# A gated unit's loop written out, with state norm and x transposes around it, and three moves in a scan layer

## The edit

The loop of the gated unit is written out chunk by chunk on TensorE, ScalarE and VectorE. The transposes of a chunk's state stand in the next chunk's second unit (into PSUM bank 3), the addition to X too; spread and scaling of the first two quarters of X stand in the last two chunks, with two of the four diagonal blocks (`diagonal_back`) and with ScalarE's Sqrt between its sigmoids. The transposes of the first two quarters of x come right behind the unit, and the adjacency product of chunk 0 goes quarter by quarter. H1 moves off the unit's buffers; a column of ones that now shares room with it is set later. In layer 3 the spread of C for the next step of VectorE is issued ahead of `add_up`; the norm of the next chunk's state is made on ScalarE at n = 15 of the chunk before (for chunks 2 and 3), its transposes at n = 0, its spread of values at n = 14; and for chunks 1 to 3 the skip term u * D_skip is a copy on ScalarE in place of two products with a diagonal matrix.

```diff
-        H1, AHT = SC[:, 0:N], SC[:, N:2 * N]
+        H1, AHT = SC[:, 9 * CH:9 * CH + N], SC[:, N:2 * N]
...
+        def spread_after(k):
+            if on_pool(k):
+                return None
+            own = [i for i in range(k + 1, STEPS) if not on_pool(i)]
+            return own[0] if own and spreads(own[0]) else None
...
         def later_pool(pool):
-            pool.wait_ge(x_ready, 4)
-            nc.gpsimd.memset(x2[:, :, P], 1.0).then_inc(ones_col, 1)
...
+            pool.wait_ge(l1_mm, 4)
+            nc.gpsimd.memset(x2[:, :, P], 1.0).then_inc(ones_col, 1)
...
-            with act.Fori(0, NCH) as c:
+            def squash(c, g):
...
+                act.wait_ge(gru_out, c * 2 + g + 1)
+                nc.scalar.activation(gate_r[g], PS[:, 4 * g, :], ACT.Sigmoid, bias=gbs[:, g, 0:1])
+                nc.scalar.activation(gate_z[g], PS[:, 4 * g + 1, :], ACT.Sigmoid, bias=gbs[:, g, 1:2]).then_inc(gate, 1)
...
+            for c in range(NCH):
                 for g in range(2):
...
-            root(0, 0)
-            xt_copy(1, 0, 4)
-            root(0, 1)
-            evac(l1_h, 1, H1, 0, 4, l1_hev)
+                    squash(c, g)
+                    if c >= 2 and g == 0:
+                        root(0, c - 2)
+            for q in range(2):
+                xt_copy(1, q, 1 + q)
+            for q in range(2):
+                evac(l1_h, q + 1, H1, q, 4 + q, l1_hev)
             root(0, 2)
+            xt_copy(1, 2, 1)
             root(0, 3)
-            for q in range(1, 4):
-                xt_copy(1, q, 4 + q)
-            for q in range(1, 4):
-                evac(l1_h, q + 1, H1, q, 4 + q, l1_hev)
+            evac(l1_h, 3, H1, 2, 6, l1_hev)
+            xt_copy(1, 3, 2)
+            evac(l1_h, 4, H1, 3, 7, l1_hev)
...
+            def h_norm(c):
+                inverse_root(h_var, c + 1, 4 * c, 4, h_log, h_root)
+                offset(dj, h_root, c + 1, 4 * c, h_off, c)
+                h_scale(c, 1)
...
+            def skip(c):
+                act.wait_ge(y_done, c)
+                for b in range(DI):
+                    m = act_copy(PS[:, 2 + b, :], u[:, b, :], scale=dskip[:, b:b + 1])
+                m.then_inc(skip_mm, 1)
...
-                if n == (1 if c == 1 else 0):
-                    inverse_root(h_var, c + 1, 4 * c, 4, h_log, h_root)
-                    offset(dj, h_root, c + 1, 4 * c, h_off, c)
-                if n == 1:
-                    h_scale(c, 1)
-                elif n == 2:
+                if n == 1 and c == 1:
+                    h_norm(c)
+                elif n == (2 if c == 1 else 0):
                     ht_copy(c, 0)
...
                     relu(c, 1)
+                elif n == 15:
+                    h_norm(c)
...
                 if c < NCH - 1:
                     save_state(k)
+                if c and n == 1:
+                    skip(c)
...
-            with pe.Fori(0, NCH) as c:
...
+            def st_transpose(q):
+                pe.wait_ge(gru_out, 2 + 2 * (q + 1))
+                if q < NCH - 1:
+                    pe.wait_ge(tanh_out, 2 + 2 * (q + 1) + 1)
+                for b in range(4):
+                    m = transpose_into(3, b * P, nst[:, 4 * q + b, :])
+                m.then_inc(st_mm, 1)
...
+            def gates(c, g):
+                pe.wait_ge(tanh_out, c * 2 + g + 1)
...
+                nc.tensor.matmul(PS[:, 4 * g + 2, :], wt[:, wi + 2, :], xs, start=True, stop=True)
+                if g == 1 and c:
+                    st_transpose(c - 1)
+                if g == 0 and c >= 2:
+                    pe.wait_ge(st_read, c - 1)
+                nc.tensor.matmul(PS[:, 4 * g + 3, :], wt[:, wh + 2, :], hx, start=True, stop=True).then_inc(gru_mm, 1)
+            for c in range(NCH):
                 for g in range(2):
...
-            pe.wait_ge(gru_out, 2 + 8)
-            nst = ns[:].rearrange("p (t i) -> p t i", i=P)
-            for q in range(4):
-                for b in range(4):
-                    m = transpose_into(4 + q, b * P, nst[:, 4 * q + b, :])
-                m.then_inc(st_mm, 1)
+                    gates(c, g)
...
                 tiles_product(q, 4 + q, XT, wt[:, 12, :], l1_h)
-            x_transpose(0)
-            features(0)
-            pe.wait_ge(l1_hev, 1)
-            adjacency_product(hj, 0, 0, 4, l1_mm)
-            for q in range(1, 4):
-                x_transpose(q)
-            for q in range(1, 4):
+            for q in range(2):
+                x_transpose(q, 1 + q)
+            pe.wait_ge(tanh_out, 2 + 2 * NCH)
+            for q in range(2):
                 features(q)
-            pe.wait_ge(l1_hev, 4)
-            adjacency_product(hj, 0, 4, NT, l1_mm)
+            pe.wait_ge(st_read, 3)
+            st_transpose(3)
+            for q in range(4):
+                if q >= 2:
+                    x_transpose(q, q - 1)
+                    features(q)
+                pe.wait_ge(l1_hev, q + 1)
+                adjacency_product(hj, 0, 4 * q, 4 * q + 4, l1_mm)
...
                 if n == 0:
                     if c:
-                        pe.wait_ge(y_done, c)
+                        pe.wait_ge(skip_mm, c + 1)
                     else:
                         pe.wait_ge(dt_ready, dt_count(0, 3))
-                    for b in range(DI):
-                        m = nc.tensor.matmul(PS[:, 2 + b, :], dg[:, b, :], u[:, b, :], start=True, stop=False, skip_group_check=True)
-                    m.then_inc(skip_mm, 1)
+                        for b in range(DI):
+                            m = nc.tensor.matmul(PS[:, 2 + b, :], dg[:, b, :], u[:, b, :], start=True, stop=False,
+                                                 skip_group_check=True)
+                        m.then_inc(skip_mm, 1)
...
             def next_chunk(c, n):
-                if n == 1:
+                if n == (1 if c == 1 else 0):
                     if c >= 2:
                         pe.wait_ge(zg_ready, 3 * (c - 1))
                     h_fill(c, 0)
-                elif n == 2:
-                    conv_part(c, 0, 0, range(0, 2))
-                elif n == 3:
-                    conv_part(c, 0, 0, range(2, 4))
-                    if c >= 2:
-                        pe.wait_ge(o_added, c - 1)
-                    conv_part(c, 1, 1, range(0, 1))
-                elif n == 4:
-                    conv_part(c, 1, 1, range(1, TAPS))
-                elif n == 6:
+                if c == 1:
+                    if n == 2:
+                        conv_part(c, 0, 0, range(0, 2))
+                    elif n == 3:
+                        conv_part(c, 0, 0, range(2, TAPS))
+                        conv_part(c, 1, 1, range(0, 1))
+                    elif n == 4:
+                        conv_part(c, 1, 1, range(1, TAPS))
+                elif n in (1, 2):
+                    conv_part(c, 0, 0, range(2 * n - 2, 2 * n))
+                elif n in (3, 4):
+                    pe.wait_ge(o_added, c - 1)
...
+            spread(next(k for k in range(STEPS) if spreads(k)))
             for k in range(STEPS):
                 c, n = k // STATES, k % STATES
-                if spreads(k):
-                    spread(k)
-                if n == 1 and 0 < c < NCH - 1:
-                    next_chunk(c + 1, n)
                 for i in sums_at(k):
+                    after = spread_after(i)
+                    if after is not None:
+                        spread(after)
                     add_up(i)
-                if c < NCH - 1 and (n != 1 or c == 0):
+                if c < NCH - 1:
...
-            with dve.Fori(0, NCH) as c:
...
+            def add_state(q):
+                dve.wait_ge(st_mm, q + 1)
+                for i in range(4 * q, 4 * q + 4):
+                    m = nc.vector.scalar_tensor_tensor(X[:, i, :], PS[:, 3, i % 4 * P:(i % 4 + 1) * P], dn[:, i:i + 1],
+                                                       X[:, i, :], ALU.mult, ALU.add)
+                m.then_inc(st_read, 1)
+                dve.wait_ge(st_read, q + 1)
...
-            def after_gru(q):
-                if q == 2:
+            for c in range(NCH):
+                to_tanh(c, 0)
+                if c >= 2:
+                    spread_of_x(c - 2)
+                mix(c, 0)
+                if c == 3:
                     diagonal_back(0)
-                dve.wait_ge(st_mm, q + 1)
-                add_scaled(q, 4 + q, dn)
-            norm(0, X, x_ready, after_gru)
-            for b in range(1, 4):
+                if c >= 2:
+                    scale_x(c - 2)
+                to_tanh(c, 1)
+                if c:
+                    add_state(c - 1)
+                if c == 3:
+                    diagonal_back(1)
+                mix(c, 1)
+            spread_of_x(2)
+            scale_x(2)
+            add_state(3)
+            spread_of_x(3)
+            scale_x(3)
+            for b in range(2, 4):
                 diagonal_back(b)
...
-                if c < NCH - 2 and n == 15:
```

(110 more changed lines are left out.)

## What the kernel has to compute

```python
def _gru_cell(x, hstate, Wih, Whh, bih, bhh):
    gi = x @ Wih.T + bih
    gh = hstate @ Whh.T + bhh
    ir, iz, inn = jnp.split(gi, 3, axis=1)
    hr, hz, hn = jnp.split(gh, 3, axis=1)
    r = jax.nn.sigmoid(ir + hr)
    z = jax.nn.sigmoid(iz + hz)
    n = jnp.tanh(inn + r * hn)
    return (1.0 - z) * n + z * hstate
# layer 0: three attention heads give edge_support, then
edge_output = _gru_cell(node_support, h, ...)
node_output = _gru_cell(edge_support, h, ...)
return de[:, None] * edge_output + dn[:, None] * node_output
# layer 1
h = features @ neigh_W.T
h = adj @ h / (adj.sum(axis=1, keepdims=True) + 1.0)
z = jnp.concatenate([features, h], axis=-1) @ lin_W.T
# layer 2: attention of one head on adj != 0
# layer 3
h = jax.nn.relu(adj @ x @ gcn_w + gcn_b)
h = (h - mu) * lax.rsqrt(var + EPS) * ln_g + ln_b
xc, z = split(h @ w_in)
u = silu(causal_conv(xc, conv_w) + conv_b)
dbc = u @ w_xp
dt, B, C = softplus(dbc[:, :8] @ w_dt + b_dt), dbc[:, 8:24], dbc[:, 24:]
# over the nodes t, 256 channels x 16 states:
hst = exp(dt[t] * A) * hst + dt[t] * B[t] * u[t];  ys[t] = hst @ C[t]
y = (ys + u * D_skip) * silu(z)
return y @ w_out
# between the layers: x = layernorm(x + layer(x, adj)), eps 1e-5
```

## Where the time went without the edit

| | |
|---|---|
| time, median of 3 runs | 922.93 us (921.26 to 923.61) |
| profiled execution | 922.9 us, its span 921.1 us |
| busy: TensorE / VectorE / ScalarE / Pool | 812.2 / 684.2 / 516.1 / 235.3 us |
| mean granted TensorE clock | 0.936 of full speed |
| 446.0 to 453.0 us | TensorE busy 0.42 us, clock 0.71; VectorE 5.31, ScalarE 3.27 |
| 453.0 to 474.6 us | TensorE busy 15.70 us, clock 0.78; VectorE 18.64, ScalarE 5.74 |
| 474.6 to 486.0 us | TensorE busy 11.36 us, clock 1.00; VectorE 0 |
| 720.0 to 780.0 us (scan) | TensorE 51.13, VectorE 51.18, ScalarE 41.64, Pool 49.99 us |
| 780.0 to 845.0 us (scan) | TensorE 51.16, VectorE 56.22, ScalarE 44.67, Pool 54.48 us |

### Its profile

One profiled execution on the slowest core, in us unless ns is written; L12 is line 12 of the kernel. 1 busy time (PEld: TensorE's weight loads), 2 busy tenths in 40 slices (PEclk: granted clock), 3 DMA queues, 4 the chain that ended last, 5 costly groups with the idle time before them and its releaser, 6 DMA issues. The chain is left out here.

```text
span 921.1 us, 11988 instructions
## 1 busy us (share of the span) xinstructions
PE 812.2 (88%) x4192; PEld 522.0 (57%) x4192; DVE 684.2 (74%) x976; ACT 516.1 (56%) x838; POOL 235.3 (26%) x135
## 2 busy tenths in 40 slices
PE   6999989999999999999589979989969889796664
PEld 6655538888888888864345559974322233331211
DVE  3986989999999999517752337863177889889997
ACT  2753537777777787535320127532566667766561
POOL 2000000000000000000020010001399879868992
PEclk8999998999999999999889989999879989897767
DMA  8689885220122021059300000000332615606310
GB/s 282 223 307 339 343 293 224 92 92 22 69 91 91 0 91 46 1 213 422 124 1 1 1 1 1 1 1 23 73 102 71 138 47 130 136 26 155 86 46 11
DMA packets 38958, 101.64 MB, mean 110 GB/s; under 512 B 6113, under 2 KB 11114, under 8 KB 32386
## 3 DMA queue, kind: packets, MB, share of 16 engines
q1 hardware_dynamic: 38354, 100.83, 33.1%
q10 hardware_dynamic: 560, 0.27, 0.1%
HBM read 75.60 MB, written 18.14 MB: 102 GB/s over the span
## 5 line engine op out<-in xcount | busy, mean ns | idle before, releaser
L1789 PE MATMUL PS<-big 128*128 128x256 f32 x768 | 194.6, 385 | 3.4 <-ACT big L1619 3.2
L221 PE MATMUL PS<-ident,big 128*128 128x128 f32 x1123 | 159.1, 282 | 41.2 <-ACT big L656 19.2
L221 PEld LDWEIGHTS PS<-ident,big 128*128 128x128 f32 x1123 | 137.6, 146 | 64.0 <-issue 39.3
L463 POOL TENSOR_TENSOR big<-big 128x1024 f32<-128x1024 f32 x64 | 149.6, 2354 | 14.0 <-DVE big L1359 9.4
L1789 PEld LDWEIGHTS PS<-big 128*128 128x128 f32 x768 | 133.7, 191 | 21.7 <-ACT big L1619 7.0
L1619 ACT ACTIVATE big<-PS 128x512 f32<-128x512 f32 x192 | 105.0, 598 | 58.8 <-PE PS L221 57.9
L1359 DVE TENSOR_TENSOR_SCAN big<-PS,stripes,big 128x512 f32<-128x512 f32 x96 | 116.6, 1263 | 4.7 <-ACT PS L722 2.4
L414 POOL MEMSET big<- 128x16 f32 x1 | 0.1, 125 | 462.6 <-DVE big L1168 462.6
L1988 DVE SCALAR_TENSOR_TENSOR big<-big,rz 128x2048 f32<-128x2048 f32 x48 | 112.7, 2350 | 0.9
L1966 DVE CUSTOM_DVE_ANT_0 big<-big 128x2048 f32<-128x2048 bf16 x48 | 109.7, 2289 | 0.1
L722 ACT ACTIVATE PS<-big,stripes 128x512 f32<-128x512 f32 x128 | 85.9, 685 | 34.5 <-DVE big L1359 34.1
(11 more groups left out here) (210 smaller groups left out, 1006.0 us busy)
## 6 DMA issues: line engine op xcount, KB each, us to landing
big<-in_adj SPq DMA_DIRECT2D x16, 2048.0 KB, 8.9
big<-at_dram SPq DMA_DIRECT2D x4, 4096.0 KB, 27.1
at_dram<-big SPq DMA_DIRECT2D x3, 4096.0 KB, 16.5
big<-b_dram SPq DMA_DIRECT2D x32, 256.0 KB, 4.3
big<-big SPq DMA_DIRECT2D x24, 256.0 KB, 4.0
big<-b_dram SPq DMA_DIRECT2D x36, 128.0 KB, 3.9
at_dram<-big SPq DMA_DIRECT2D x1, 3072.0 KB, 18.4
big<-e_dram SPq DMA_DIRECT2D x3, 1024.0 KB, 6.8
```

The source lines that it names most:

```text
L221: return nc.tensor.transpose(PS[:, bank, col:col + P], src, ident[:])
L463: nc.gpsimd.tensor_tensor(dbu[k % 3], du2[c % 2][:, 2 * (n % 2):2 * (n % 2) + 2, :], bb[group % 2][:, pair_of(k) % 2, :].unsqueeze(1).to_b ...
L1789: m = nc.tensor.matmul(PS[:, 4 + k // 3, 0:256], hw[:, jt, h, :], qt[v % 4][:, 256 * c:256 * c + 256], start=(h == 0 and jt == 0), stop=(h ...
```

## On the chip

Change in run time: -0.67%.

| | before | after |
|---|---|---|
| time, median of 20 runs each | 922.76 us | 916.46 us |
| ratio of the two, 95% interval | | 0.9933 (0.9915 to 0.9952) |
| span of the profiled execution | 921.1 us | 914.9 us |
| a: start of attention's last copy out (ScalarE) | 401.30 | 402.96 |
| b: from a to the first product of `tiles_product` with the 14th weight tile, behind chunk 0's adjacency product | 83.75 | 78.36 |

The time falls by 6.3 us, about half of the 12 us forecast, and inside the range. One of the 20 runs after was a slow one (1222.5 us at a granted clock of 0.64); the ratio leaves it out.

What follows compares the result with a forecast made beforehand. TensorE was taken to bound the gated unit, and VectorE, with TensorE close behind, the last layer. 922.9 us less 4 us from the unit and 8 us from the last layer gave 911 us, range 902 to 920.

Steps and rivals of the forecast that it cites:

- 4 us from the unit: Gated unit and first adjacency product: net gain 4 us, perhaps nothing, with TensorE as the limit of the unit.
- 8 us from the scan layer: Last layer, VectorE the limit: two thirds of its 12.4 us of waits for a spread go, 8 us.
- the loop stretches by 7 us: Gated unit's loop: VectorE's added work in the last two chunks, ScalarE's table switches and TensorE's 12 more transposes cost 7 us.
- the chain behind it shortens by 8 us: Behind the gated unit: two of VectorE's four quarters of addition, spread and scaling move into the loop, about 8 us less.
- 3 us more come from the product that runs beside it: First adjacency product: half of it runs while the other half is made, some 3 us gained.
- the row: Timeline behind the gated unit: VectorE's chain from 454.2 to 470.6 us, TensorE read as mostly idle in between.
- VectorE's waits for a spread of C (12.4 us from 700 to 908 us): Last layer: all waits of VectorE's weighing product for a spread, 12.4 us; two thirds should go, 8 us.
- waits for Pool or ScalarE: Last layer: the rest of the 12.4 us comes back as waits for Pool's products or ScalarE, which gets six more copies.
- the 5.5 us for which TensorE stood waiting for the scaled state: Last layer: TensorE stands 5.5 us for the next chunk's scaled state, delaying VectorE's spread; an earlier norm removes such waits.
- the 1.9 us of TensorE: Last layer: skip products, 1.9 us, sit where VectorE's spread comes late; the skip on ScalarE takes such waits away.
- The strongest way to the other side: Unit's last chunks stretch 12 us, lower clock costs 3 us, skip on ScalarE gives back 8 us: 924 us; slower 0.04.

## Afterwards

### Why the prediction held in its range, and where its steps missed

**The cause of the measured outcome.** The gain comes from the gated unit's part of the change: two quarters of the norm chain behind the unit's loop went into the loop, and the first adjacency product starts earlier, quarter by quarter. With that part alone the kernel took 917.4 us against 922.5 us (ratio 0.9948, 0.9924 to 0.9972); with layer 3's part alone 921.3 us (0.9996, 0.9967 to 1.0026), no gain clear of noise. The full change took 916.5 us (0.9933, 0.9915 to 0.9952). How much of the unit's part is the norm in the loop and how much the product in pieces, no run separates.

**Inside the range, though two thirds of the forecast gain did not come.** The forecast added 4 us from the unit and 8 us from the scan layer. The unit gave 3.2 to 5.4 us in the profiles, the scan layer nothing that is clear of noise. That the time still fell into 902 to 920 us is owed to the width of the range: the unit's 4 us alone, at 919 us, would have been enough.

**The unit: right in kind and about right in size.** The forecast said that TensorE bounds the loop, that the loop stretches by 7 us, that the chain behind it shortens by 8 us, and that 3 us more come from the product that runs beside it, net 4 us. Measured: the unit is 4.8 us longer, VectorE's last scaling comes 7.1 us sooner after the unit's end, and the end of the first adjacency product 10.2 us sooner (21.9 us instead of 32.1 us), net 5.4 us. In two kernels with the same unit the eight products named below met a lower clock, and the net was 3.2 us (the unit's part alone) and 3.6 us (the skip put back). The stretch was put too high: of the additions, spreads and scalings that VectorE got, some lie in its waits for each tanh, 0.8 to 0.9 us before and none in the last two chunks after. One reading of the row was wrong: TensorE is not mostly idle behind the unit, as the forecast says, but busy 15.70 us of the 21.6 us from 453.0 to 474.6 us, at a clock of 0.78.

ScalarE's table switches came as forecast, two in each of the last two chunks, 1.28 us a load; the loop form had one in every chunk (as at 439.70 us), which the written-out one has only ahead of the first. The Trainium skill, "ScalarE: Activation LUTs", section "What ACT_TABLE_LOAD costs", gives about 1.28 us for the load and 1.38 us more for a drain; this trace agrees with the first and has no such drain around these loads: the Tanh ends at 448.30 us, the load starts at 448.32, and the Sqrt at 449.62.

What is left behind the unit is a new chain in engine order. ScalarE's Sqrt for the last quarter stands behind a copy of transposes, which TensorE makes only behind the adjacency product of the first two quarters, so that VectorE waits 3.07 us for the Sqrt; and TensorE in turn waits 1.53 us for a diagonal block that VectorE does last.

**The scan layer: the step that failed.** The forecast took VectorE's waits for a spread of C (12.4 us from 700 to 908 us) for a cost that goes by two thirds, 8 us, when the spread is issued early. They did go: 15.7 to 3.8 us from 690 to 905 us. But the scan stage, from the first scan to VectorE's last scaling, stayed at 251.0 us (250.3 before), as the waits for ScalarE's decays rose from 2.4 to 15.0 us. With the early spreads alone the same happened (waits of 3.8 and 14.0 us, stage 250.1 us). ScalarE is in order too: its Silu waits for TensorE's convolution, a table load of 1.28 us stands behind it, and then come the decays. The wait for the spread lay over that one and hid it. The time with the early spreads alone was 919.7 us against 922.1 us (ratio 0.9972, 0.9947 to 0.9997), a gain just clear of noise that its profiled stage does not show and that is far under 8 us. The forecast did name waits for Pool or ScalarE as what gives back a part, and gave them 4 us, a third of what ScalarE's took.

**The norm a step earlier: it lost what it won.** The forecast took the 5.5 us for which TensorE stood waiting for the scaled state as something to win; the wait of VectorE behind it was only 1.7 us. Making the norm of the next chunk's state at n = 15 of the chunk before, with its transposes and convolution moved along, won 2.6 us in chunk 2 and lost 3.0 us in chunk 0 and 1.3 us in chunk 1: the norm there stands ahead of a table switch, two Silu and the switch back, and the decays behind them come 2.96 us late at the end of either chunk. With norm, transposes and convolution put back, both waits were gone, and the kernel took 913.3 us (ratio 0.9913, 0.9884 to 0.9941), with the scan stage at 247.7 us instead of 251.0 us, of which 1.5 us are the stage's end at another clock. So the earlier norm gave nothing; that it cost something is likely and not shown, as the intervals of the times overlap.

**The skip on ScalarE.** Forecast as part of the 8 us. With it put back on TensorE, the scan stage was 250.1 us instead of 251.0 us, so beside the early norm it moved nothing that can be seen. The rows say why the 1.9 us of TensorE were no limit there: at the start of chunk 2 the skip products ran from 807.48 us, behind the spread at 807.13 us that VectorE waited for, and not ahead of it.

**The strongest way to the other side** was a unit stretched by 12 us, a lower clock in the first adjacency product (3 us), and a scan that gives back all of its 8 us. Its sum was given as 924 us; from 911 us the three terms (5, 3 and 8 us) make 927 us. The stretch did not come; of the rest, the decays came late in the scan (12.6 us of new waits, against 11.9 us saved), and the clock did fall in two of the kernels with the new unit: the same eight instructions took 3.67 us at a granted clock of 1.00 and 5.29 us in a stretch at 0.81. The kernel before had such a stretch too, its first eight at 462.49 us took 5.46 us, but there VectorE's chain lay over them.

### What to carry to other kernels

A wait says where an engine stood, not that it would have run on: before a wait is counted as gain, look up when the engine's next operand was written, and by which in-order queue; the decay that VectorE needed next was made from 5 us after the start of the products that held up the spread, with or without the early spread. Work that is moved to "one step earlier" on an in-order engine with table switches has to be placed against what already stands there: here a norm ahead of a switch pair made the decays 2.96 us late, twice. And a chain of norm and transposes behind a loop bound by TensorE can go into the loop, if the engine that takes it up has waits of its own to fill.

### What the runs showed of the hardware

The stretch from the end of layer 1's first adjacency product to the first scan (stage c) took 181.7 to 181.8 us in four kernels and 178.1 to 178.5 us in three. The change only sets a column of ones later there. The three all have the unit's change, but so does one of the four, the kernel with the skip put back on TensorE, at 181.68 us. The difference goes with TensorE's granted clock. From 120 to 140 us into the stretch it was 0.91 in the four and 1.00 in the three, and from 160 to 180 us, just ahead of the scan, 0.83 in the four and 0.91 in the three. The kernel before and the kernel after at the second place, busy time by stretch (PE, PEld, DVE, ACT, POOL, clock, DMA share, GB/s):

```profile
651.00:659.00 8.00, 8.00 (x13) 2.93 (x13) 1.38 (x2) 4.23 (x8) 2.66 (x3) 0.67 0.40 103
```

```profile
646.00:653.00 7.00, 7.00 (x15) 2.61 (x14) 1.38 (x2) 4.44 (x8) 1.53 (x2) 0.88 0.46 123
```

TensorE was busy all through both, and held the lower level (1.2 GHz) for a good part of the first and little of the second; a group of four products there took 3.78 us before and 2.69 us after. So 3.2 of the 6.2 us between the two profiled spans go with the clock, and are not shown to be the change's. The Trainium skill, "TensorE: Matmul & The Clock Gate", section "Part 1: The HAM clock gate (the "warmup" mystery)", gives these two levels, and says that the moment of the change differs from run to run of one kernel. The rows here show such a difference between kernels; no profile shows one kernel with both. Only the mean clock of whole executions is on record for one kernel: with the skip put back on TensorE eight of ten had 0.931 to 0.934, with a median of 919.1 us, and two had 0.943 and 0.945, with 915.9 and 914.5 us.
